# Dense attention on one core: the tiles of the maxima leave in even-odd pairs, two in front of and two behind each chunk's scores

### Which function is being tuned?

```python
scores = jnp.einsum('bhqd,bhkd->bhqk', Q, K) / math.sqrt(Dh)
scores = jnp.where(causal, scores, -inf)
w = softmax(scores, axis=-1)      # needs the maximum of every query's row
out = jnp.einsum('bhqk,bhkd->bhqd', w, V)
```

### Which lines change?

Both the goals and the place of the copied pair change. The work is the same, only its order differs. In a strip with a copied pair the pair stood after 7 of the fourteen tiles and now stands after 8. The number of steps issued in front of, between and behind a chunk's two score pairs was 2, 1, 0; 1, 2, 0; 4, 2, 1; 2, 0, 1 over four chunks and is 2, 0, 2 in each. In the third chunk the two in front are the copied pair. Tiles alone per chunk go from 3, 3, 5, 3 to 4, 4, 2, 4 in such a strip, and from 3, 3, 7, 3 to 4, 4, 4, 4 in a strip without a copy.

```diff
             per_strip = GROUP * BLOCKS - 2 * len(pairs)
             for kc in reversed(range(units[n][2] if pairs else 0)):
-                for p in reversed(range(len(pairs))):
-                    at = kc * per_strip + (per_strip * (2 * p + 1)) // (2 * len(pairs))
+                for p in range(len(pairs)):
+                    at = kc * per_strip + 2 * BLOCKS
                     steps.insert(at, ("copy", n, (kc, *pairs[p])))
...
-        FOUR = ((2, 3, 3), (4, 6, 6), (10, 12, 13), (15, 15, 16))
+        FOUR = ((2, 2, 4), (6, 6, 8), (10, 10, 12), (14, 14, 16))
```

### What does the profiler show before the change?

How to read it: one execution, slowest core, us unless ns; L and a number is a source line. 1 busy time by engine, 2 the same in 40 slices (tenths; PEclk the granted TensorE clock), 3 DMA queues, 4 the chain that set the end, 5 groups by cost and what they waited for, 6 DMA issues and landing times. The chain is left out here.

```text
span 4953.0 us, 83899 instructions
## 1 busy us (share of the span) xinstructions
PE 4525.7 (91%) x31872; PEld 2446.8 (49%) x31872; DVE 3753.8 (76%) x8597; ACT 3099.9 (63%) x3661; POOL 1711.7 (35%) x921
## 2 busy tenths in 40 slices
PE   6599997875999999999999999999999998899999
PEld 5355555762443334433334433334433333788888
DVE  8577775775888888888888888888888874655555
ACT  5366664442668877788877788877788886222222
POOL 5200000112556641556641556641556540400000
PEclk9699998886899999999999999999999999999999
DMA  6733322766100301400301400301400000210100
GB/s 192 190 92 84 80 76 86 227 235 127 38 14 7 61 16 26 69 13 6 61 16 26 69 13 6 61 16 26 70 12 6 12 12 22 68 40 22 43 22 9
DMA packets 271628, 280.93 MB, mean 57 GB/s; under 512 B 82489, under 2 KB 202297, under 8 KB 269481
## 3 DMA queue, kind: packets, MB, share of 16 engines
q1 hardware_dynamic: 262460, 228.82, 16.7%
q0 software_dynamic: 6912, 45.22, 6.0%
q10 hardware_dynamic: 1852, 1.53, 0.2%
HBM read 167.92 MB, written 105.97 MB: 55 GB/s over the span
## 5 line engine op out<-in xcount | busy, mean ns | idle before, releaser
L980 ACT ACTIVATE probs_dense<-psum 128x1024 f32<-128x1024 f32 (+3 forms) x2304 | 2076.3, 952 | 500.4 <-PE psum L917 319.3
L1051 DVE TENSOR_REDUCE maxes_dense<-psum 128x1 f32<-128x512 f32 x3152 | 1961.0, 684 | 320.1 <-PE psum L875 318.3
L875 PE MATMUL psum<-keys,queries_dense 62*128 62x512 f32 (+3 forms) x4176 | 1395.2, 447 | 135.5 <-DVE maxes_dense L1044 46.7
L875 PEld LDWEIGHTS psum<-keys,queries_dense 62*128 62x128 f32 x4176 | 625.9, 188 | 1203.4 <-DVE maxes_dense L1051 819.3
L957 PE MATMUL psum<-probs_dense,values 128*32 128x512 f32 (+3 forms) x9216 | 1145.0, 574 | 0.0
L917 PE MATMUL psum<-queries_dense,keys 64*128 64x512 f32 (+3 forms) x4608 | 1066.3, 422 | 73.4 <-ACT max_runs L1004 42.9
L1123 POOL TENSOR_TENSOR max_copies<-max_copies,max_runs 128x1024 f32<-128x1024 f32 x168 | 400.0, 2381 | 1338.8 <-ACT max_copies L1004 1338.8
L917 PEld LDWEIGHTS psum<-queries_dense,keys 64*128 64x128 f32 x4608 | 502.3, 187 | 273.1 <-ACT probs_dense L980 107.0
L1044 DVE CUSTOM_DVE_ANT_0 masked_scores_dense<-psum,causal_add 128x128 f32<-128x128 f32 (+3 forms) x1024 | 452.1, 489 | 181.8 <-PE psum L875 174.4
L1125 POOL TENSOR_SCALAR max_copies<-max_copies 128x1024 f32<-128x1024 f32 x168 | 464.9, 2767 | 14.8
L1044 DVE CUSTOM_DVE_ANT_0 masked_scores_sparse<-psum,after_add 128x512 f32<-128x512 f32 x512 | 326.1, 687 | 106.8 <-PE psum L864 105.9
(11 more groups left out here) (308 smaller groups left out, 6223.2 us busy)
## 6 DMA issues: line engine op xcount, KB each, us to landing
v_scratch<-ve_s SPq DMA_DIRECT2D x96, 256.0 KB, 3.5
queries_dense<-parts_scratch SPq DMA_DIRECT2D x384, 64.0 KB
keys<-parts_scratch POOLq DMA_DIRECT2D x42, 512.0 KB, 19.6
parts_scratch<-part_high SPq DMA_DIRECT2D x16, 1024.0 KB, 4.3
parts_scratch<-part_low SPq DMA_DIRECT2D x16, 1024.0 KB, 7.1
values<-v_scratch POOLq DMA_DIRECT2D x8, 2048.0 KB, 43.0
queries_sparse<-parts_scratch SPq DMA_DIRECT2D x192, 64.0 KB
own_keys<-parts_scratch SPq DMA_DIRECT2D x192, 64.0 KB
```

What stands on the lines that cost most here:

```text
L875: m = pe.matmul(bank[:, 0:width], q[rows(h, TROWS), h // 2, b * P:(b + 1) * P], k[rows(h, TROWS), h // 2, kc * STRIP:kc * STRIP + width], ...
L980: act.activation(probs[i % 6][:, :, first_col:STRIP], psum[:, at2:at2 + 2, first_col:STRIP], ACT.Exp, scale=SCALE, **extra).then_inc(exp_d ...
L1051: m = dve.tensor_reduce(mx[:, h * BLOCKS + b, kc:kc + 1], bank, AX.X, ALU.max)
```

### What were the times without the change?

| | before |
|---|---|
| time, median of three | 4952.58 us |
| profiled execution: own time, span | 4954.8 us, 4953.0 us |
| TensorE / VectorE / ScalarE / GpSimd busy | 91% / 76% / 63% / 35% |
| the same from 1400 to 2400 us, dense attention | 956.0 / 852.6 / 788.5 / 542.5 us |
| granted clock there | 0.99 |
| maxima of tiles (line 1051) | 3152 of 684 ns, 1961.0 us |
| exponentials (line 980) | 2304 of 952 ns, 2076.3 us |
| TensorE's weight loads for tiles (line 875), idle before them with VectorE's maxima as releaser, 1400 to 4400 us | 758.8 us |

### What did the forecast say?

The prediction took TensorE, VectorE and ScalarE as close to saturation together in the dense stage, coupled by short rings. Strips with a copy +140 us and diagonal strips -72 us gave +68 us, a little less: 5015 us, range 4915 to 5090.

### Faster or slower?

Run time went up by 5.1%.

The kernel after the change takes 5212.9 us (median of eight runs, 5201.69 to 5218.96) against 4955.33 us before on the same chip: ratio of the means 1.0514, 95% interval 1.0500 to 1.0528, 257.6 us slower by the medians and 257.2 by the two profiled spans (5210.2 and 4953.0 us). It was forecast slower, but at 5015 us with 5090 us as the upper bound.

A forecast was written before the change was run, and what follows sets the result against it.

The forecast's parts named there:

- The chunk that goes from three tiles to four: Dense stage, strips with a copied pair: four tiles need 2.52 us, some 0.4 us more, 1.2 us per strip.
- The chunk with the copied pair: Third chunk of a dense strip with a copy: two tiles instead of five, 3.0 us after 3.51, 0.5 less.
- The diagonal strips: Dense strips without a copy: evenly spread tiles give back 1.0 us each, -72 us over 72 strips.
- Pairs by themselves: Dense stage: whole pairs save little, since an odd leftover tile already runs beside a score; no size given.
- The way to the other side: Dense strips with a copy break even, the light third chunk absorbing VectorE's backlog: 4867 us; faster by over 0.2%: chance 0.22.

### Why the forecast had the direction right and the size wrong

The main cause of the 257 us is a loop through one PSUM bank. The tiles of the maxima go round three PSUM banks. With three tiles per chunk of scores each has a bank to itself. The change gives most chunks four, and the fourth tile must wait until VectorE has reduced the first, 1.27 us after that left; the fourth tile, the product with the values and the next chunk stand in one order on TensorE, so the next chunk cannot start until 0.42 + 1.00 us later. Such a chunk takes 2.69 us where one of three tiles took 2.13. With each maximum shortened from 684 to 420 ns the chunk fell to 2.44 us, by one maximum's saving, while VectorE was busy for only 1.46 us of it; the same shortening left the old kernel's chunks of three at 2.13 us. With all four tiles ahead of the scores, so that more of TensorE's work stood behind the wait, the chunk grew to 3.18 us and the kernel to 5628.6 us. By an estimate at most 32 of the 257 us come from the granted clock, which stood at the lower of its two levels for 184 us of this stage instead of 120.

- **The chunk that goes from three tiles to four.** The forecast saw that the tiles move from 3, 3, 5, 3 to 4, 4, 2, 4 per chunk and that three banks cannot hold them, but priced a chunk of four at VectorE's rate, 4 x 0.63 = 2.52 us, 0.4 us more than before. This is the step that failed. VectorE's rate is a floor; what holds is the latency of a bank's turn (0.53 us from the tile to VectorE's start, 0.68 us for the maximum, 0.06 us back) plus all that TensorE has behind the wait. It is 0.56 us more per chunk: 3 x 0.56 x 216 = 363 us against 3 x 0.4 x 216 = 259 us forecast, the largest part (104 us) of the 198 us by which the forecast fell short. The forecast's own sum is also a little low: 1.2 us more and 0.5 less is 0.7 us per strip and not 0.65, which is 151 us and not 140.
- **The chunk with the copied pair.** Forecast to shrink from 3.51 to 3.0 us, it shrank to 3.29. Its second score pair waits until ScalarE has copied 1024 columns (1.02 us); the copy starts only 0.54 us after its pair of tiles leaves, and score pair, tiles and product with the values follow it. 216 x 0.22 = 48 us came back, not the 108 that 0.5 us would give, another 60 us of the shortfall.
- **The diagonal strips.** Forecast 1.0 us less per strip over 72 strips, measured 9.85 to 9.09 us, 0.76 less, over the 64 strips that are diagonal: 49 us instead of 72. The other eight of the 72 have full-width tiles and gained about nothing. The mechanism held in the diagonal ones (the stack of four tiles in front of one chunk's scores is gone).
- **Pairs by themselves.** It was said that whole even-odd pairs save little, since an odd tile left over already runs beside a score of the other half. The first part held: the same counts with the pair behind the scores split took 5227.1 us, 14 us (0.3%) more than the change's 5212.9 us. The Trainium skill's "TensorEngine Tiling (Array Packing)", Key Properties, says that different tiles of the array can load weights and multiply in parallel; here the trace agrees, as a pair of score products of 512 columns, an even and an odd head, passes in 0.40 us, and 0.40 us is also the median of a single one in the same stretch.
- **The way to the other side** was that VectorE's backlog would be absorbed by the light third chunk. It could not be: the loop holds inside each chunk, and VectorE had 0.21 us of idle time in every one.
- **The copy's place** was given no cost of its own. Moved alone it cost nothing (4956.9 against 4955.6 us). It matters together with the new goals: with the copied pair left behind seven tiles, one chunk less per strip has four tiles, and the kernel took 5078.2 us.

The terms as measured, each from one strip times the number of strips: 363 - 48 - 49 = 266 us, against 257. Taken over all chunks of the two traces, each from one product with the values to the next, chunks that took on a fourth full-width tile, the heads of units included, cost 375 us; those with a copied pair gave back 65, those with narrow tiles 45, the seven with seven full-width tiles 13, and the ends of units 6. That is 247 us; the other 10 lie ahead of the dense attention's first product with the values and behind its last.

The Trainium skill's "TensorEngine Tiling (Array Packing)", PSUM Bottleneck, says that tiling speeds up TensorE but not the emptying of PSUM. Here the trace agrees: the two tiles of a pair take TensorE some 0.3 us (2504.89 to 2505.22, when the scores start), and VectorE 1.3 us.

### What carries over to other kernels?

Where one in-order engine fills a ring of N buffers, count the fills in one period of its work: the fill number N + 1 closes a loop of fill latency, the consumer's time on a single buffer, and everything that stands behind that fill in the order up to the next period. Price the period by this loop and by the consumer's rate, and take the longer; here they were 2.69 and 2.48 us, and the unloaded period was 2.13. Spread such fills by the time between them and not by tidy pairs: here the fourth fill cost 0.56 us per period, and whole pairs of even and odd heads against split ones made 14 us in all. A period that is long for another reason carries more fills: the chunk with the copied pair took five tiles in 3.51 us, and shorter maxima did not shorten it.

### What did the runs show that was not expected?

- Shortening VectorE's commonest instruction by 39% (684 to 420 ns, 1961.0 to 1173.2 us of busy time) brought the kernel before only from 4953.3 to 4893.9 us, though VectorE had been busy for 85% of the stretch from 1400 to 2400 us. High busy time did not mean that its work was on the path.
- Idle time of the weight loads with VectorE as releaser, 819.3 us at line 875 in the kernel before, is nearly the same after (816.4 us) although the chunks grew. Two parts of it moved against each other. The shadow of the product with the values, 0.84 us at the head of a chunk, makes 600 us before and 440 us after. The wait that costs the time, 0.51 us at the second tile behind the scores, makes 19 us before and 216 us after (419 times). A sum by releaser hid it.
